# Down products of a mixture of experts: one float32 product, or three float32r passes of split operands

**Trace summary.** The page is one execution under the profiler, slowest core; times in us unless marked ns, Lnnn a source line. Parts: engine busy times, 40 slices in busy tenths (PEclk is TensorE's granted clock), DMA queues, the critical chain, the costliest instruction groups (busy, mean ns, idle before and its releaser), DMA issues.

```text
span 480.5 us, 9238 instructions
## 1 busy us (share of the span) xinstructions
PE 454.4 (95%) x3048; PEld 318.1 (66%) x3078; DVE 342.3 (71%) x806; ACT 259.4 (54%) x489; POOL 353.2 (74%) x393
## 2 busy tenths in 40 slices
PE   3488999999999999999999899999999999999997
PEld 3445677666776667766667576666666666666685
DVE  4668988889988898888788546556565656665422
ACT  8452777677777777767677663332323232333231
POOL 4743888897988778887678978686868685958353
PEclk9799999999999999999999899999999999999999
DMA  7456424343443323333330040405050505050501
GB/s 217 143 156 198 124 91 128 108 127 99 124 131 99 122 92 100 123 113 112 90 90 16 5 175 1 177 1 198 0 201 0 199 1 199 1 198 1 198 1 44
DMA packets 37127, 50.45 MB, mean 105 GB/s; under 512 B 5208, under 2 KB 29816, under 8 KB 36056
## 3 DMA queue, kind: packets, MB, share of 16 engines
q1 hardware_dynamic: 35624, 47.37, 30.3%
q10 hardware_dynamic: 1456, 2.49, 1.7%
HBM read 38.30 MB, written 10.63 MB: 102 GB/s over the span
## 4 chain that ended last, share of the span: by engine, by line
PE 85%; DVE 9%; issue 2%; POOL 2%; DMA 1%; ACT 0%; SPq 0%; DVEq 0%; ACTq 0%
PE ps_b L1248 13%; PE ps_s L1104 9%; PE ps_o L1158 9%; PE ps_s L1051 8%; PE ps_s L1053 8%; PE ps_s L1052 8%; PE ps_s L1138 5%; PE ps_s L1102 5%; DVE mx L868 4%; PE ps_s L1142 3%; DVE xn L783 1%; PE ps_t L1171 1%; PE ps_a L1202 1%; POOL ex L564 1%; PE ps_t L1186 1%
## 5 line engine op out<-in xcount | busy, mean ns | idle before, releaser
L868 DVE TENSOR_REDUCE mx<-ps_s 128x2 f32<-128x512 f32 (+1 forms) x192 | 125.8, 683 | 25.6 <-PE ps_s L1104 23.7
L675 ACT ACTIVATE probs<-ps_s 128x512 f32<-128x512 f32 x192 | 108.5, 594 | 44.2 <-PE ps_s L1138 26.6
L583 POOL TENSOR_TENSOR v_ones<-v_ones,k_apart 128x512 f32<-128x512 f32 x64 | 84.6, 1326 | 46.6 <-DVE v_ones L1004 45.9
L742 ACT ACTIVATE turned<-ps_s 128x512 f32<-128x512 f32 x80 | 47.9, 599 | 103.6 <-PE ps_s L1053 103.6
L1004 DVE TENSOR_TENSOR v_ones<-turned,ps_s 128x512 f32<-128x512 f32 x80 | 54.6, 683 | 63.6 <-PE ps_s L1053 47.3
L1104 PE MATMUL ps_s<-k_apart,q_all 96*128 96x512 f32 x192 | 95.3, 515 | 1.3 <-DVE mx L868 0.8
L541 POOL TENSOR_SCALAR_AFFINE_SELECT probs<-probs 128x512 f32<-128x512 f32 (+1 forms) x96 | 75.4, 796 | 26.6 <-ACT probs L675 26.0
L1248 PE MATMUL ps_b<-v_ones,wd_sb 128*128 128x512 f32 (+1 forms) x160 | 73.0, 565 | 0.0
L1158 PE MATMUL ps_o<-probs,v_ones 128*32 128x128 f32 (+1 forms) x1024 | 52.2, 333 | 1.4 <-POOL probs L541 1.4
L494 POOL TENSOR_SCALAR q_late<-q_all,own 104x512 fp32r<-104x512 f32 x32 | 50.3, 1580 | 3.8 <-DMA q_all<-mT 3.8
L1102 PE MATMUL ps_s<-mask_q,ident_b 128*128 128x256 bf16 (+1 forms) x162 | 49.3, 304 | 2.8 <-issue 1.6
(11 more groups left out here) (177 smaller groups left out, 854.4 us busy)
## 6 DMA issues: line engine op xcount, KB each, us to landing
k_apart<-comb_rows SPq DMA_DIRECT2D x8, 2048.0 KB, 7.4
qk_rows<-hilo SPq DMA_DIRECT2D x32, 256.0 KB, 2.3
k_apart<-qk_rows SPq DMA_DIRECT2D x188, 32.0 KB
q_all<-qk_rows SPq DMA_DIRECT2D x45, 128.0 KB, 2.9
k_late<-qk_rows SPq DMA_DIRECT2D x48, 64.0 KB, 2.0
out<-x_all SPq DMA_DIRECT2D x7, 256.0 KB, 2.4
wmod_sb<-in_wgu ACTq DMA_DIRECT2D x5, 256.0 KB, 3.0
q_all<-mT SPq DMA_DIRECT2D x64, 8.0 KB
```

The costliest lines, as they stand in the source:

```text
L583: g.tensor_tensor(h, h, w.rearrange("i (t e p) -> i e t p", t=T, e=E)[:, k - NSH], ALU.mult).then_inc(hid_weighed, 1)
L675: s.activation(probs[u][:, 512 * half:512 * half + 512], ps_s[2 + r % 2][:, :], ACT.Exp, scale=SCALE).then_inc(exp_done, 1)
L868: v.reduce_max(mx[:, 1 if heads == 2 else 0, NG * a + head:NG * a + head + heads], ps_s[r % 2][:, :].rearrange("p (g q) -> p g q", g=heads ...
```

**Old kernel.**

| | before |
|---|---|
| time, median of 3 | 482.2 us |
| profiled execution | 483.07 us, span 480.5 us |
| TensorE busy | 454.4 us (95%) |
| VectorE busy | 342.3 us (71%) |
| ScalarE busy | 259.4 us (54%) |
| GpSimd busy | 353.2 us (74%) |
| chain that ended last | TensorE 85%, VectorE 9% |
| of it, down products (L1248) | 13% |

**Computes.**

```python
h = _layernorm(x) * (1 + cb) + sb
comb = ...                        # (N, E) weights of the kept routed experts
g = jnp.einsum('nh,eih->nei', h, we_gate)
u = jnp.einsum('nh,eih->nei', h, we_up)
eo = jnp.einsum('nei,ehi->neh', jax.nn.silu(g) * u, we_down)
y = jnp.einsum('neh,ne->nh', eo, comb)
sh = jax.nn.silu(h @ ws_gate.T) * (h @ ws_up.T) @ ws_down.T
x = x + gb * (y + sh)
```

**Patch.** Each down product becomes three float32r passes: high weights by high values, low weights by high values, high weights by low values. The weights are split once, late in attention: the high parts by ScalarE, the low parts (weights less high parts) by VectorE. The values of each expert are split behind the weighing: the high part by ScalarE, the low part by GpSimd for the two shared experts and by VectorE for the eight routed ones. The parts live in tiles of attention that are free by then, four buffers of each. A `hid` buffer is free for the next value once its low part is made, no longer once its down product is done. The table of times is written anew for the feed-forward part, with shifts for the first and last groups; the stages of attention keep their order numbers.

```diff
+        spread_q = [q_late[(B - 2 + n) % NL][:, :, :, :].rearrange("p a g q -> p (a g q)") for n in range(NL)]
+        hid_hi, hid_lo = ([spread_q[n // 2][:, 2 * N * (n % 2) + at:2 * N * (n % 2) + at + N] for n in range(NH)] for at in (0, N))
+        wd_hi, wd_lo = ((k_late[n % NQ][:, 0:NSH, :].rearrange("p a q -> p (a q)"),
+                         q_all[n % NQ][:, :, :].rearrange("p a q -> p (a q)")) for n in (B - 3, B - 2))
+        wd_raw = wd_sb[:, 0:NSH * D], wd_sb[:, NSH * D:]
...
+        def low_parts(s):
+            i, k = divmod(s, NX)
+            return (hid_lo_done[0], NSH * i + k + 1) if k < NSH else (hid_lo_done[1], E * i + k - NSH + 1)
...
+            def hid_low(i, k):
+                s = NX * i + k
+                pool.wait_ge(hid_hi_done, s + 1)
+                g.tensor_tensor(hid_lo[s % NH], hid[s % NH], hid_hi[s % NH].bitcast(F32), ALU.subtract
+                                ).then_inc(low_parts(s)[0], 1)
...
+            def wd_high(_):
+                act.wait_ge(ffn_loaded, 16)
+                act.wait_ge(exp_scores, NR * (B - 2))
+                for dst, raw in zip(wd_hi, wd_raw):
+                    s.activation(dst, raw, ACT.Copy).then_inc(wd_hi_done, 1)
+
+            def hid_high(i, k):
+                n = NX * i + k
+                if k < NSH:
+                    act.wait_ge(hid_ready, n + 1)
+                else:
+                    act.wait_ge(hid_weighed, E * i + k - NSH + 1)
+                if n < NH:
+                    act.wait_ge(exp_scores, NR * (B - 1 + n // 2))
+                else:
+                    act.wait_ge(down_done, n - NH + 1)
+                s.activation(hid_hi[n % NH], hid[n % NH], ACT.Copy).then_inc(hid_hi_done, 1)
...
                 if NX * i + k >= NH:
-                    dve.wait_ge(down_done, NX * i + k - NH + 1)
+                    dve.wait_ge(*low_parts(NX * i + k - NH))
...
+            def wd_low(_):
+                dve.wait_ge(wd_hi_done, 2)
+                dve.wait_ge(exp_scores, NR * (B - 1))
+                for dst, raw, high in zip(wd_lo, wd_raw, wd_hi):
+                    v.tensor_tensor(dst, raw, high.bitcast(F32), ALU.subtract).then_inc(wd_lo_done, 1)
+
+            def hid_low(i, k):
+                s = NX * i + k
+                dve.wait_ge(hid_hi_done, s + 1)
+                v.tensor_tensor(hid_lo[s % NH], hid[s % NH], hid_hi[s % NH].bitcast(F32), ALU.subtract
+                                ).then_inc(low_parts(s)[0], 1)
...
             def down(i, k):
-                if k < NSH:
-                    pe.wait_ge(hid_ready, NX * i + k + 1)
-                else:
-                    pe.wait_ge(hid_weighed, E * i + k - NSH + 1)
+                n = NX * i + k
                 if k == 0:
                     if i == 0:
-                        pe.wait_ge(ffn_loaded, 16)
+                        pe.wait_ge(wd_lo_done, 2)
                         pe.wait_ge(v_copied, 2 * B)
                     else:
                         pe.wait_ge(y_copied, 2 * i)
-                for j, cols in enumerate(pieces(i)):
-                    ins = mm((ps_b, ps_o)[j][:, 0:cols.stop - cols.start], wd_sb[:, k * D:k * D + D],
-                             hid[(NX * i + k) % NH][:, cols], start=k == 0, stop=k == NX - 1, skip_group_check=True)
-                    if k == NX - 1 and j == 0:
-                        ins.then_inc(down_done, 1)
+                w_hi, w_lo = (w[k >= NSH][:, D * (k - NSH * (k >= NSH)):][:, 0:D] for w in (wd_hi, wd_lo))
+                pe.wait_ge(hid_hi_done, n + 1)
+                for w, part in ((w_hi, hid_hi), (w_lo, hid_hi), (w_hi, hid_lo)):
+                    if part is hid_lo:
+                        pe.wait_ge(*low_parts(n))
+                    for j, cols in enumerate(pieces(i)):
+                        ins = mm((ps_b, ps_o)[j][:, 0:cols.stop - cols.start], w, part[n % NH][:, cols],
+                                 start=k == 0 and w is w_hi and part is hid_hi, stop=k == NX - 1 and part is hid_lo,
+                                 skip_group_check=True)
+                        if k == NX - 1 and j == 0 and part is hid_lo:
+                            ins.then_inc(down_done, 1)
                 if k < NX - 1 or i == G - 1:
                     ins.then_inc(down_done, 1)
```

The table of times of one group, before and after, in the parts that matter:

```diff
-        gu.2 308.70, gu.3 311.03, down.0 312.14, down.1 313.07, gu.4 313.46, down.2 314.14, gu.5 314.50,
-        gu.6 317.18, down.3 318.00, gu.7 320.87, gu.8 322.31, down.4 322.85, gu.9 323.76, down.5 326.18,
-        down.6 327.02, down.7 327.13, down.8 327.77, down.9 332.21, y_turn 340.99""",
+        gu.0 308.76, gu.1 312.65, gu.2 315.78, gu.3 316.03, gu.4 318.58, gu.5 320.22, down.0 320.55,
+        gu.6 320.86, down.1 322.36, gu.7 323.58, down.2 325.23, gu.8 325.39, down.3 328.35, gu.9 328.53,
+        down.4 330.53, down.5 332.15, down.6 337.28, down.7 338.67, down.8 339.99, down.9 341.30""",
...
+        hid.0 332.32, hid.1 333.31, hid.2 337.35, hid.3 337.59, hid.4 339.01, hid.5 339.94, hlo.2 340.21,
+        hid.6 340.84, hlo.3 341.95, hid.7 342.71, hlo.4 344.15, hlo.5 345.89, hid.8 347.49, hlo.6 347.60,
+        hid.9 350.35, hlo.7 352.98, hlo.8 356.84, hlo.9 359.04""",
...
+        hlo.0 334.84, weigh.2 334.89, hlo.1 335.58, weigh.3 336.44, weigh.4 336.81, weigh.5 338.32,
+        weigh.6 339.17, weigh.7 345.10, weigh.8 346.17, weigh.9 347.63""",
```

More of the change, by code:

```diff
@@ L46 @@
 ONCE = {
-    "act": """
+    ("act", "once"): """
         clear_v.0 -30.31, load_down 4.61, clear_k.1 10.83, clear_v.3 23.55, clear_v.2 25.89,
@@ L50 @@
         w_high.1 116.32, w_load.2 122.83, w_high.2 128.44, w_load.3 135.50, w_high.3 143.45,
[L51 to L54, removed]
+        w_load.4 165.34, w_high.4 185.69, wd_high 271.67""",
+    ("dve", "once"): """
+        gate_sizes 31.91, wd_low 309.13""",
+    ("pool", "once"): """
         feed_constants -11.02, own_rows 10.94, ones_v.0 14.67, ones_rows 18.17, mask_rows 26.26,
@@ L57 @@
         w_low.2 141.35, w_low.3 164.91, w_low.4 224.80""",
-    "sp": """
+    ("sp", "once"): """
         put_ones.0 -106.23, put_ones.1 3.38, put_gates 3.43, load_gates 19.33, put_ones.2 19.43""",
@@ L62 @@
 ATTENTION = {
[L63 to L83, removed]
+    ("pe", "prepare"): """
+        x_turn 0.00, qk.0 3.36, qk.1 6.24, v 10.03""",
+    ("pe", "maxima"): """
+        max.0 28.13, max.1 28.38, max.2 29.00, max.3 30.13, max.4 31.21, max.5 32.49, max.6 32.90,
+        max.7 35.12, max.8 35.95, max.9 36.82, max.10 40.52, max.11 40.75""",
@@ new lines @@
+    ("pe", "reach"): """
+        m_turn 44.08""",
+    ("pe", "weigh"): """
+        exp.0 49.21, exp.1 49.85, exp.2 51.71, exp.3 52.61, exp.4 53.60, exp.5 55.34, exp.6 57.25,
+        exp.7 58.03, exp.8 59.69, exp.9 59.79, values.0 60.45, values.1 60.45, exp.10 61.11, exp.11 63.13,
+        values.2 64.71, values.3 64.72, values.4 66.30""",
+    ("pe", "leave"): """
+        o_turn 70.12, on_turn 73.04, wo 74.13""",
+    ("act", "prepare"): """
+        h1 0.00, h1_high 0.95, hi 11.15, v_copy 12.93""",
@@ new lines @@
+    ("act", "reach"): """
+        m_copy 44.19, late_act.1 49.01, late_act.0 56.04""",
+    ("act", "weigh"): """
+        aexp.0 50.95, aexp.1 51.10, aexp.2 51.66, aexp.3 52.04, aexp.4 54.74, aexp.5 55.61, aexp.6 56.66,
+        aexp.7 56.78, aexp.8 60.27, aexp.9 60.53, aexp.10 60.99, aexp.11 61.83""",
+    ("act", "leave"): """
+        o_copy 67.23, on_copy 72.45""",
+    ("dve", "prepare"): """
+        stats 0.00, norm 13.84, h1_low 17.07, rope.0 24.42, rope.1 28.58""",
+    ("dve", "maxima"): """
+        dmax.0 46.11, dmax.1 46.19, dmax.2 47.66, dmax.3 47.71, dmax.4 47.91, dmax.5 48.75, dmax.6 49.71,
+        dmax.7 55.07, dmax.8 56.56, dmax.9 57.52, dmax.10 61.08, dmax.11 61.24""",
@@ new lines @@
+    ("dve", "reach"): """
+        neg 61.40""",
+    ("dve", "leave"): """
+        onorm 89.90, gated 93.68""",
+    ("pool", "prepare"): """
+        rstd 0.00, add 22.38, lo 26.16""",
+    ("pool", "reach"): """
+        late_pool.2 63.19, late_pool.3 63.51""",
+    ("pool", "weigh"): """
+        mask.0 66.77, mask.1 69.53, mask.2 70.64, mask.3 72.62, mask.4 74.75, mask.5 75.20""",
+    ("pool", "leave"): """
+        x1 95.74""",
+    ("sp", "move"): """
+        put 0.00, get_q 0.74, get_k 3.23, get_late 20.93""",
@@ L84 @@
+    ("sp", "reach"): """
+        m_put 25.10""",
 }
 FEED = {
-    "pe": """
-        x2_turn 276.66, logits 280.20, counts 290.81, comb_turn 295.93, gu.0 303.78, gu.1 303.91,
-        gu.2 308.70, gu.3 311.03, down.0 312.14, down.1 313.07, gu.4 313.46, down.2 314.14, gu.5 314.50,
-        gu.6 317.18, down.3 318.00, gu.7 320.87, gu.8 322.31, down.4 322.85, gu.9 323.76, down.5 326.18,
-        down.6 327.02, down.7 327.13, down.8 327.77, down.9 332.21, y_turn 340.99""",
-    "act": """
-        h2 277.02, h2hi 287.89, silu.0 304.82, silu.1 305.25, silu.2 307.37, silu.3 312.57, silu.4 314.50,
-        silu.5 315.37, silu.6 315.64, silu.7 318.62, silu.8 319.85, silu.9 325.36, y_copy 333.93""",
@@ L95 @@
```

(81 more changed lines are left out.)

**Predicted.** TensorE was taken to bound the feed-forward phase; 11.4 us gained in seven groups and 0 to 1.6 in the last gave some 470 us alone. With 4 to 5 us given back the forecast was 474 us, range 466 to 482.

**Outcome.** Slower: a run takes 2.8% more time than it did.

The changed kernel takes 496.19 us (median of 4 runs, 495.6 to 499.17) against 483.12 us for the kernel before beside it: a ratio of 1.028, 95% interval 1.0219 to 1.0341. The forecast was 474 us. The profiled execution took 495.6 us, with a span of 493.9 us, 13.4 us over the 480.5 of before.

A forecast was written before the change was run, and what follows sets the result against it.

The forecast's parts named there:

- the gain on TensorE: Feed-forward down products: three float32r passes for one float32 product give back 0.16 us each, 11.4 us over 70 products.
- the half passes of the last group: Last group's products, cut into halves of 256 columns: gain 1.6 us, or lose up to 5 if weight loads pace; counted 0 to 1.6.
- VectorE's load: Feed-forward groups: eight differences of 0.68 us add 5.4, making about 20.1 us of a period that should shrink to 22.4.
- All that was to be given back: TensorE waits of half a microsecond per group, 1 us at the end, up to 1 at the change of phase: 4 to 5.
- The way to the other side: VectorE's SBUF-only differences stretch GpSimd's weighing; GpSimd passes 24 us per group, sets the period: 487 us; slower overall had 0.17.
- A longer chain per expert: Before a product's third pass a value needs two more steps, about 1.3 us; some TensorE waits expected.
- ScalarE's roundings: Per feed-forward group ScalarE gets ten roundings of about 0.64 us and stays near 60% busy.
- The change of phase: Splitting the weights there was to cost up to 1 us.

**Why the prediction was wrong.**

**The main cause.** The change adds to VectorE, for each routed expert, the difference that makes the low part of its value (raw value less high part). Both its operands lie in SBUF, and such an operation and GpSimd's weighing, which reads SBUF too, hold each other up: in the changed kernel 21 of the 64 differences took over 0.85 us in place of 0.68, and each ended 0.55 us after the GpSimd product that was running when it started. With one operand of 48 of the 64 differences taken from PSUM, everything else alike, the kernel took 484.2 us in place of 496.2, these differences 678 ns in place of a mean of 894, and the weighing 1339 in place of 1510. This takes back 12 of the 13 us by which the change is slower. The Trainium skill, on its page "SBUF — State Buffer", section "Who interferes with whom", says that a VectorE instruction with two SBUF inputs contends with a GpSimd instruction that reads SBUF, and that one with at most one SBUF input doesn't, outside VectorE's modes that use both ports. This trace agrees for the differences, and for the product that reads one operand from PSUM: 683 ns before and 679 after.

**What bounds the kernel before, and the gain on TensorE: right, the size a little high.** TensorE was said to bound the feed-forward phase, and three passes at 0.23 us for 0.86 of the float32 product to give back 0.16 us per product, or 11.4 us in seven groups. With VectorE's 64 differences left out a product took 0.70 us, and from the first group's scaling to the last's it was 155.2 us in place of 164.7: 22.2 us per group in place of 23.5, 9.5 us in all. The expected 22.4 per group had been taken from a period of 24, which is 23.53 in the trace. Open was whether the half passes of the last group go by their columns or by their weight loads: they took 0.12 us each, half of 0.23, so six of them 0.72 where the float32 product took 0.86.

**VectorE's load: the term that failed.** VectorE was worked out at its old 14.70 us plus eight differences at 0.68, some 20.1 us per group, with TensorE waiting half a microsecond per group. That took the durations from a profile in which VectorE seldom read SBUF twice while GpSimd worked. In the changed kernel VectorE is busy 88.50 of 94 us, or 23.1 us of a period of 24.54, and TensorE idles 7.3 of these 94 us, nearly 2 us per group and not 0.5. The eight differences took 7.2 us and not 5.4. (All that was to be given back was stated as 4 to 5 us; half a microsecond in seven groups, 1 at the end and up to 1 at the change of phase come to 4.5 to 5.5. The step is small beside the miss of 22 us.) Old operations grew too: the norm of a group by 4 x 0.43 us. More than half of that isn't from the differences: with all 64 left out the norm took 833 ns, against 579 before and 1004 with the change, so it belongs to the rest of the change.

**The way to the other side: the mechanism named, its reach too small.** It was said that differences reading SBUF alone would stretch GpSimd's weighing until GpSimd passed 24 us per group, with the kernel at 487 us. The weighing did grow, from 1332 to 1510 ns, but GpSimd stayed at 83.54 of 94 us: 21.8 per group, 1.6 above the 20.2 worked out for it. VectorE came 3.0 above its 20.1. The blocking was counted on GpSimd alone; counted on both it would have shown VectorE nearest to its limit. How the 12 us divide between the two engines isn't shown, as the operand from PSUM frees both at once. In that kernel VectorE is as busy as ever (89.48 of 94 us), but a group takes it 21.6 us, and TensorE is busy for 92.88 of the 94.

**A longer chain per expert, or ScalarE's roundings: not the cause.** One more step before the third pass was thought to cost a part of the waits. With the differences made but not waited for by the product the kernel took 496.6 us, no less. ScalarE's ten roundings per group all stand in the kernel without the 64 differences, which had 22.2 us per group.

**The change of phase: mis-sized.** Up to 1 us was counted for splitting the weights there. The first group is scaled 6.3 us later (317.8 against 311.5), in the kernel without the 64 differences as well (317.6), which therefore took 478.8 us and not the 470 to 474 that TensorE's gain alone would have given. The new order has a share in it: the last attention scores came at 278.6 us before, at 282.4 with the change, and at 284.8 with the new order and no split at all; a division of attention's output stands behind a norm there and comes 3.0 us later. Putting back only the stages that enter and route the first two groups gave 493.7 us, not clearly different from 496.2 by the intervals. How the rest of the 6.3 us divides between the experts' order and the splits at that place stays open.

**The pieces together.** From 496.2 us it is 12.0 to the kernel with 48 differences freed of the blocking, and 5.5 more to the one with none of the 64 (484.2 to 478.8). The 5.5 hold the differences' own time and the blocking left in the first and last group; no run separates the two. The late start is some 6 more. By this estimate the kernel would take about 472.5 without all three, near the 470 counted for TensorE alone.

**What to carry to other kernels.**

```profile
394.10 0.68 DVE L1128 TENSOR_TENSOR q_late<-v_ones,q_late 128x512 fp32r<-128x512 f32 x1
```

The page "SBUF — State Buffer" of the Trainium skill, section "Who interferes with whom", describes the loser as blocked for the whole instruction of the other; the power here, which also reads SBUF, differs, and the measurement decides.

- The norm, with one SBUF tensor and per-partition scalars, was also held up, though it reads one tensor only: median 340 ns before, 1306 after, from 290 to 455 us. Of its 24 operations there 6 took over 0.45 us before and 20 after, and each of these ended 0.08 to 0.09 us after a GpSimd operation. So the rule of two SBUF inputs doesn't explain it. In which mode VectorE ran it, no run here shows.
